# Expert groups of a mixture-of-experts stage: 39 of 256 rows become 32 of 256 and 7 of 128

### What does this kernel compute?

```python
def _moe(x, rw, rb, w1, b1, w2, b2):            # D=256, FF=1024, E=8, K=2
    router_weights = jax.nn.softmax(xf @ rw + rb, axis=-1)
    topw, topi = jax.lax.top_k(router_weights, K)
    topw = jax.nn.softmax(topw, axis=-1)
    combine = jnp.zeros((T, E), xf.dtype).at[jnp.arange(T)[:, None], topi].add(topw)
    h = jax.nn.gelu(jnp.einsum('td,edf->etf', xf, w1) + b1[:, None, :], approximate=False)
    eo = jnp.einsum('etf,efd->etd', h, w2) + b2[:, None, :]
    out = jnp.einsum('etd,te->td', eo, combine)
```

### What was edited?

The 39 groups become 32 slots of 256 rows (pairs) and 7 of 128 (singles); one single follows every four pairs. Each expert gets whole pairs for its rows and singles for what is left; the table works out both kinds and has 19 steps in place of 14, some of several instructions. A single's steps take 128 rows: half the transposes and half the second layer's matmuls, and in the first layer as many matmuls as before with 128 columns each, four of its results to a PSUM bank. The weights are loaded whole for each group. `compact` maps rows over 15 borders in place of 7.

```diff
-ROWS_SORTED = E * REGION + (E - 1) * GROUP
+HALF = GROUP // 2
+PAIRS = 2 * B * S // GROUP
+SINGLES = E - 1
+GROUPS = PAIRS + SINGLES
+EVERY = PAIRS // (SINGLES + 1)
+SLOTS = [slot for i in range(PAIRS) for slot in [i] + ([PAIRS + i // EVERY] if i % EVERY == EVERY - 1 and i < PAIRS - EVERY else [])]
+ROWS_OF = [GROUP if slot < PAIRS else HALF for slot in SLOTS]
...
-        for i in range(14):
-            plan.step("vector", "table", b, "a", i, us=0.3, after=[("table", b, "a", i - 1)] if i else [("run", b, "a")])
+        for i in range(TABLE_STEPS):
+            plan.step("vector", "table", b, "a", i, us=0.4, after=[("table", b, "a", i - 1)] if i else [("run", b, "a")],
+                      takes=[] if i else ["prob"], gives=["prob"] if i == TABLE_STEPS - 1 else [], prob=("prob", "table"))
...
+    bank, n, steps = ("bank", ("group_turn", g)), ROWS_OF[g], FT * ROWS_OF[g] // (2 * S)
+    f = n / GROUP
+    plan.step("tensor", "group_turn", g, "b", us=0.44 * f, after=[("group_load", g, "b")],
+              behind=[("expert", g - 1, "b", 1 if ROWS_OF[g - 1] == GROUP else 0)] if g else [], takes=["bank"], gives=["x"], x=x, bank=bank)
+    plan.step("vector", "group_turned", g, "b", us=0.15 + 0.54 * f, after=[("group_turn", g, "b")], takes=["xt"], gives=["bank"], xt=xt, bank=bank)
+    for i in range(steps):
+        bank = ("bank", ("expert", i, g))
+        plan.step("tensor", "expert", g, "b", i, us=1.73 if n == GROUP else 1.8,
+                  after=[("group_turned", g, "b"), ("w1_load", g, "b")] + ([("expert", g, "b", i - 1)] if i else []),
+                  behind=[("expert_out", g - 1, "b")] if g and i == 1 else [],
...
-            for j in range(2):
-                f = 2 * s.part + j
+            n = S if s.kind == "ff" else ROWS_OF[b]
+            per_bank = 2 * S // n
+            for j in range(per_bank):
+                f = per_bank * s.part + j
                 for kt in range(KT):
-                    ins = pe.matmul(bank[:, 0, j * S:(j + 1) * S], weight[:, kt, f * P:(f + 1) * P], xt[:, kt, :],
+                    ins = pe.matmul(bank[:, 0, j * n:(j + 1) * n], weight[:, kt, f * P:(f + 1) * P], xt[:, kt, 0:n],
                                     start=(kt == 0), stop=(kt == KT - 1))
...
-            for q in range(QT):
+            for q in range(QT if s.kind == "out" else ROWS_OF[b] // P):
                 for kt in range(kts):
                     ins = pe.matmul(bank[:, 0, q * D:(q + 1) * D], heads[:, kt, q * P:(q + 1) * P], weight[:, kt, :],
...
-            for j in range(2):
-                f = 2 * s.part + j
-                ins = act.activation(hidden[:, f, :], bank[:, 0, j * S:(j + 1) * S], ACT.Gelu, bias=b1[:, f:f + 1])
+            n = ROWS_OF[b]
+            per_bank = 2 * S // n
+            for j in range(per_bank):
+                f = per_bank * s.part + j
+                ins = act.activation(hidden[:, f, 0:n], bank[:, 0, j * n:(j + 1) * n], ACT.Gelu, bias=b1[:, f:f + 1])
...
+    elif s.part == 6:
+        v.tensor_tensor(t["pairs"], c["ends"][:, 1:E + 1], c["ends"][:, 0:E], ALU.subtract)
+        ins = v.tensor_tensor(t["passed"], across(c["ends"][:, 1:E + 1], PAIRS), along(c["slots"][:, 0:PAIRS], E), ALU.is_le)
...
+    elif s.part == 8:
+        v.tensor_scalar(t["singles"], t["left"], 0.0, None, ALU.max)
+        ins = v.tensor_tensor(t["passed"], t["passed"], across(t["gap"], PAIRS), ALU.mult)
...
-            expert[b] = sp.value_load(k.owner[0:1, b:b + 1], min_val=0, max_val=E - 1)
+            expert[b] = sp.value_load(k.owner[0:1, SLOTS[b]:SLOTS[b] + 1], min_val=0, max_val=E - 1)
             until.wait_ge(*freed(s, "w1"))
             sp.dma_start(tile(s, "w1"), k.expert_w1[expert[b]]).then_inc(k.own(s), 16)
...
-            sp.dma_start(tile(s, "x"), rows_of(k.sorted_in, first)).then_inc(k.own(s), 16)
+            sp.dma_start(tile(s, "x")[:, 0:n // P, :], rows_of(k.sorted_in, bass.ds(first, n))).then_inc(k.own(s), 16)
```

More of the change, by code:

```diff
@@ L26 @@
 GROUP = S
-GROUPS = 2 * B * S // GROUP + E - 1
+HALF = GROUP // 2
[5 more added lines that the diff above has]
+ROWS_OF = [GROUP if slot < PAIRS else HALF for slot in SLOTS]
 REGION = B * S + GROUP
-ROWS_SORTED = E * REGION + (E - 1) * GROUP
+SPARE = E * REGION + 4 * GROUP
+ROWS_SORTED = SPARE + (SINGLES + 1) * HALF
 CLEAR_AFTER = 13
@@ L518, in first_half @@
     route_steps(plan, b, xt, turned, z)
+TABLE_STEPS = 19
 def route_steps(plan, b, xt, turned, z):
@@ new lines, in expert_steps @@
+    f = n / GROUP
[7 more added lines that the diff above has]
+                  behind=[("expert_out", g - 1, "b")] if g and i == 1 else [],
+                  takes=["bank"] + (["hidden"] if i == 0 else []), gives=["xt", "w1"] if i == steps - 1 else [], xt=xt, w1=w1,
@@ L653, in expert_steps @@
                   hidden=hidden, bank=bank)
-        plan.step("scalar", "gelu", g, "b", f, us=0.87, after=[("expert", g, "b", f), ("b1_load", g, "b")], behind=[("gelu", g, "b", f - 1)] if f else [],
-                  gives=["bank"] + (["b1"] if f == FT // 2 - 1 else []),
+        plan.step("scalar", "gelu", g, "b", i, us=0.87 if n == GROUP else 1.4, after=[("expert", g, "b", i), ("b1_load", g, "b")],
+                  behind=[("gelu", g, "b", i - 1)] if i else [], gives=["bank"] + (["b1"] if i == steps - 1 else []),
@@ L656, in expert_steps @@
                   bank=bank, hidden=hidden, b1=b1)
     bank = ("bank", ("expert_out", g))
-    plan.step("tensor", "expert_out", g, "b", us=7.0, after=[("gelu", g, "b", FT // 2 - 1), ("w2_load", g, "b")],
+    plan.step("tensor", "expert_out", g, "b", us=7.0 * f, after=[("gelu", g, "b", steps - 1), ("w2_load", g, "b")],
               behind=[("expert", g + 1, "b", 0)] if g + 1 < GROUPS else [],
               takes=["bank"], gives=["hidden", "w2"], bank=bank, hidden=hidden, w2=w2)
-    plan.step("vector", "group_sum", g, "b", us=0.69, after=[("expert_out", g, "b"), ("b2_load", g, "b")], takes=["y"],
+    plan.step("vector", "group_sum", g, "b", us=0.15 + 0.54 * f, after=[("expert_out", g, "b"), ("b2_load", g, "b")], takes=["y"],
@@ L686, in tensor_program @@
             until.wait_ge(*freed(s, "bank"))
+            n = S if s.kind == "turn" else ROWS_OF[b]
             for kt in range(KT):
-                for q in range(QT):
-                    ins = pe.transpose(bank[:, 0, kt * S + q * P:kt * S + (q + 1) * P], x[:, q, kt * P:(kt + 1) * P], k.identf)
+                for q in range(n // P):
+                    ins = pe.transpose(bank[:, 0, kt * n + q * P:kt * n + (q + 1) * P], x[:, q, kt * P:(kt + 1) * P], k.identf)
             ins.then_inc(k.own(s), 1)
@@ L779, in tensor_program @@
                 weight = tile(s, "w2")
-                until.wait_ge(*done("gelu", b, "b", FT // 2 - 1))
+                until.wait_ge(*done("gelu", b, "b", FT * ROWS_OF[b] // (2 * S) - 1))
                 until.wait_ge(*done("w2_load", b, "b"))
@@ L891, in as_hidden, with rows_of @@
     return qs.rearrange("p h t -> p (h t)").bitcast(F32).rearrange("p (f t) -> p f t", t=S)
-def rows_of(sorted_rows, first):
-    return sorted_rows[bass.ds(first, GROUP), :].rearrange("(q p) d -> p q d", p=P)
+def rows_of(sorted_rows, rows):
+    return sorted_rows[rows, :].rearrange("(q p) d -> p q d", p=P)
 def scalar_program(act, k, phase):
@@ L979, in scalar_program @@
         elif s.kind == "group_store":
+            n, slot = ROWS_OF[b], SLOTS[b]
+            first = slot * GROUP if slot < PAIRS else PAIRS * GROUP + (slot - PAIRS) * HALF
             until.wait_ge(*done("group_sum", b, "b"))
-            act.dma_start(k.sorted_out[b], tile(s, "y")).then_inc(k.own(s), 16)
+            act.dma_start(rows_of(k.sorted_flat, slice(first, first + n)), tile(s, "y")[:, 0:n // P, :]).then_inc(k.own(s), 16)
         else:
@@ L1015, in vector_program @@
             rows = k.rows.rearrange("p b t k -> p (b t k)")
-            n = rows.shape[1]
-            per_row = lambda x: x.unsqueeze(1).broadcast_to([P, n, E - 1])
+            n, parts = rows.shape[1], 2 * E - 1
+            start, shift = [x.rearrange("p e k -> p (e k)") for x in (k.part_start, k.part_shift)]
+            per_row = lambda x: x.unsqueeze(1).broadcast_to([P, n, parts])
             if s.part == 0:
+                v.tensor_tensor(k.step, shift[:, 1:2 * E], shift[:, 0:parts], ALU.subtract)
                 ins = v.tensor_copy(k.row_f, rows)
             elif s.part == 1:
-                ins = v.tensor_tensor(k.past, k.row_f.unsqueeze(2).broadcast_to([P, n, E - 1]), per_row(k.run[:, 0, 1:E]), ALU.is_ge)
+                ins = v.tensor_tensor(k.past, k.row_f.unsqueeze(2).broadcast_to([P, n, parts]), per_row(start[:, 1:2 * E]), ALU.is_ge)
             elif s.part == 2:
-                ins = v.tensor_tensor(k.past, k.past, per_row(k.gap[:, 0:E - 1]), ALU.mult)
+                ins = v.tensor_tensor(k.past, k.past, per_row(k.step), ALU.mult)
             elif s.part == 3:
@@ L1131, in vector_program @@
             until.wait_ge(*freed(s, "xt"))
```

(112 more changed lines are left out.)

5 lines of the change are left out of this document (2 added, 3 removed).

### What does the profiler show before the change?

How to read it: one execution, slowest core, us unless ns; L and a number is a source line. 1 busy time by engine, 2 the same in 40 slices (tenths; PEclk the granted TensorE clock), 3 DMA queues, 4 the chain that set the end, 5 groups by cost and what they waited for, 6 DMA issues and landing times. The chain is left out here.

```text
span 3080.0 us, 58767 instructions
## 1 busy us (share of the span) xinstructions
PE 2882.7 (94%) x22700; PEld 2320.2 (75%) x22700; DVE 1704.9 (55%) x4064; ACT 1335.1 (43%) x2955; POOL 985.5 (32%) x1103
## 2 busy tenths in 40 slices
PE   6899999999999889985999999979999999999996
PEld 5778787777888767764888888846777777777774
DVE  4655656876665877363100010067667777777564
ACT  3444454555455454341222222234545555555443
POOL 2212324444323444222000000063334454445343
PEclk8999999999999989886999999989999999999998
DMA  9663535576553573734667666374345545464342
GB/s 157 90 88 58 73 50 83 81 113 82 67 79 54 86 113 70 183 57 157 226 213 219 207 193 205 103 140 67 61 71 77 81 82 85 72 85 77 46 53 42
DMA packets 394593, 319.15 MB, mean 104 GB/s; under 512 B 151711, under 2 KB 378271, under 8 KB 394303
## 3 DMA queue, kind: packets, MB, share of 16 engines
q1 hardware_dynamic: 371062, 276.77, 48.6%
q0 software_dynamic: 8272, 23.73, 2.8%
q10 hardware_dynamic: 14981, 14.89, 1.7%
HBM read 134.33 MB, written 37.22 MB: 56 GB/s over the span
## 5 line engine op out<-in xcount | busy, mean ns | idle before, releaser
L944 ACT ACTIVATE a_prob<-a_bank 128x512 f32<-128x512 f32 (+1 forms) x640 | 332.9, 601 | 138.2 <-PE a_bank L740 133.9
L1082 DVE TENSOR_REDUCE a_maxima<-a_bank 128x2 f32<-128x512 f32 (+3 forms) x576 | 338.8, 641 | 75.9 <-PE a_bank L720 74.6
L944 ACT ACTIVATE c_prob<-c_bank 128x512 f32<-128x512 f32 (+1 forms) x512 | 262.9, 600 | 126.6 <-PE c_bank L740 125.9
L969 ACT ACTIVATE b_group_hidden<-b_bank,b_b 128x256 f32<-128x256 f32 x312 | 130.8, 470 | 421.8 <-PE b_bank L802 421.8
L1082 DVE TENSOR_REDUCE c_maxima<-c_bank 128x6 f32<-128x462 f32 (+2 forms) x448 | 263.2, 632 | 42.4 <-PE c_bank L720 42.0
L802 PE MATMUL b_bank<-b_group_xt,b_w 128*128 128x256 f32 x1248 | 284.2, 381 | 0.8 <-DVE b_group_xt L1132 0.8
L786 PE MATMUL b_bank<-b_w,b_group_hidden 128*128 128x256 f32 x1248 | 275.8, 379 | 0.9 <-ACT b_group_hidden L969 0.9
L786 PEld LDWEIGHTS b_bank<-b_w,b_group_hidden 128*128 128x128 f32 x1248 | 237.0, 190 | 33.5 <-ACT b_group_hidden L969 1.3
L802 PEld LDWEIGHTS b_bank<-b_group_xt,b_w 128*128 128x128 f32 x1248 | 235.6, 191 | 32.0 <-DVE b_group_xt L1132 1.2
L847 PE MATMUL a_bank<-a_causal_b,keep_identb 128*128 128x256 bf16 (+1 forms) x768 | 241.2, 314 | 13.5 <-DMA a_qs<-a_shift 9.3
L1137 DVE TENSOR_TENSOR b_group_y<-b_bank,b_b 128x512 f32<-128x512 f32 x39 | 26.9, 691 | 364.4 <-PE b_bank L786 364.4
(11 more groups left out here) (240 smaller groups left out, 6250.7 us busy)
## 6 DMA issues: line engine op xcount, KB each, us to landing
b_w<-in_L_xattn_e_w SPq DMA_DIRECT2D x78, 1024.0 KB, 7.1
a_qs<-a_parts_q SPq DMA_DIRECT2D x384, 128.0 KB, 4.7
c_qs<-c_parts_q SPq DMA_DIRECT2D x288, 128.0 KB, 3.9
a_ks<-a_parts_k SPq DMA_DIRECT2D x192, 128.0 KB, 5.8
c_ks<-c_parts_k SPq DMA_DIRECT2D x96, 128.0 KB, 5.4
b_group_x<-sorted_in SPq DMA_DIRECT2D x39, 256.0 KB, 6.5
sorted_out<-b_group_y ACTq DMA_DIRECT2D x39, 256.0 KB, 5.0
sorted_in<-a_zeros SPq DMA_DIRECT2D x8, 1024.0 KB, 8.7
```

Source lines behind the costliest of these rows:

```text
L944: act.activation(prob[0:rows, first:first + cols], bank[0:rows, 0, 0:cols], ACT.Exp, scale=SCALE).then_inc(k.own(s), 1)
L969: ins = act.activation(hidden[:, f, :], bank[:, 0, j * S:(j + 1) * S], ACT.Gelu, bias=b1[:, f:f + 1])
L1082: v.tensor_reduce(maxima[:, q:q + qn, h:h + n].rearrange("p q h -> p h q"), bank[:, 0, 0:cols].rearrange("p (j q n) -> p j q n", j=n, q=qn ...
```

### How fast was the old version?

| | us |
|---|---|
| time, median of 3 runs (lowest to highest) | 3110.82 (3109.06 to 3114.44) |
| the profiled execution's own time | 3081.85 |
| its span in the profile | 3080.0 |
| TensorE (PE) busy | 2882.7 (94%) |
| VectorE (DVE) busy | 1704.9 (55%) |
| ScalarE (ACT) busy | 1335.1 (43%) |
| GpSimd (POOL) busy | 985.5 (32%) |
| the expert stage in the trace, first matmul to last store issue | about 1438 to 2000 |

### What happened to the run time?

The kernel needs nearly the same time, 0.48% less.

| | before | after |
|---|---|---|
| time, median of 20 runs (lowest to highest), us | 3107.77 (3096.86 to 3118.43) | 3092.28 (3085.35 to 3100.23) |
| ratio, 95% interval | | 0.9952, 0.9940 to 0.9963 |
| the profiled execution's own time, us | 3081.85 | 3088.21 |

The change made the kernel 15.5 us faster; 3074 us had been forecast, from a median of 3110.82 us.

A forecast was written before the change was run, and what follows sets the result against it. TensorE was taken to bound the expert stage, where the change acts. 45 us saved less 7 and 3 us given back made 35 us: 3074 us predicted, with 3062 to 3092.

The forecast's parts named there:

- 45 us less TensorE work in the expert stage: Expert stage: seven groups shrunk to 128 rows each save 6.5 us of TensorE work, 45 us for seven.
- 7 us given back at the short groups: Expert stage: 1 us allowed per short group for the hand-over between its GELU and second layer, 7 us.
- 3 us given back by a longer table: Group table ahead of the expert stage: 14 to 19 steps, about 4 us longer, 3 us given back.
- a short group saves 6.5 us: Expert stage, per short group: second layer 3.5 us less, transposes 0.3 us, first layer 2.7 us.
- The way to a slower kernel: Late short-group weights cancel the 45 us; longer table and attention-end order add 5 to 8: 3117 us; slower 0.04.

The follow-up runs named there:

- second profile of the kernel before: The kernel before run once more with nothing changed, for a second profile next to the others; 3108.68 us in one run.

### Why was the prediction wrong: right in the stage, blind to the placement of the tiles?

The prediction was a sum: 45 us less TensorE work in the expert stage, 7 us given back at the short groups, 3 us given back by a longer table, 35 us gained. The kernel gained 15.5 us (3107.77 to 3092.28 us, ratio 0.9952, 0.9940 to 0.9963).

**Main cause of the outcome: the short groups save 41 us, but the change also moves every large SBUF tile by 96 bytes, and that costs 28 us in the attention phases, above all in the first, whose DMA transfers take longer.** The diff replaces a kept tile of 32 bytes per partition by two of 64 bytes,

```diff
-    k.gap = keep.sb("gap", [P, E])
+    k.part_start, k.part_shift = [keep.sb(n, [P, E, 2]) for n in ("part_start", "part_shift")]
```

and all tiles behind them start 96 bytes later. The kernel before with nothing but 96 unused bytes there took 3132.56 us against 3102.5 us: ratio 1.009 (1.0071 to 1.0109), 28 us. The kernel before in which seven of the 39 groups are computed for 128 of their 256 rows only, with nothing moved, the other half of these groups left uncomputed, and table, loads and stores as they were, took 3065.4 us against 3108.76: ratio 0.9868 (0.9848 to 0.9888), 41 us. The product, 0.9868 x 1.009 = 0.9957, lies within the interval of the change as measured (0.9952, 0.9940 to 0.9963).

The step that failed is the one that wasn't written down: that the attention phases outside the stage stay as they are, a term put at nothing. Against the second profile of the kernel before, the part ahead of the stage's first first-layer matmul went from 1461.6 to 1475.0 us and the part behind the last from 1093.6 to 1101.3: 21.1 us lost, where the stretch between them gained 41.6 us. The order of the instructions on TensorE, ScalarE and GpSimd did stay. The time of the transfers didn't. The work of the main DMA queue (its share of 16 engines times the span) went with the place at which the large tiles start, whichever kernel it was:

| start of the large tiles past a multiple of 256 bytes (later than in the kernel before) | work of the main queue, us | runs |
|---|---|---|
| 0 (128 later) | 1383, 1384 | changed kernel with 32 unused bytes; kernel before with 128 |
| 128 (the same, or 256 later) | 1488, 1497, 1493, 1494 | kernel before, twice; changed kernel with 160 unused bytes; short groups alone |
| 224 (96 later) | 1568, 1566 | changed kernel; kernel before with 96 unused bytes |

A start 256 bytes later left the work where it was in the kernel before (1493 us against 1488 and 1497). From 128 to 224 the kernel before lost 28 us; from 128 to 0 it gained 19 us (3087.66 us against 3108.76, ratio 0.9939, 0.9919 to 0.9960). The eight profiles, one execution each, show it above all in the first attention phase: up to the stage's first first-layer matmul it took 1430.3 and 1445.0 us at 0, 1439.7 to 1461.6 at 128 and 1475.0 and 1478.0 at 224, and TensorE stood idle in it for 134 and 140, 132 to 149, and 157 and 159 us. The part behind the last first-layer matmul took 1095.6 and 1097.9, 1089.4 to 1099.6, and 1101.3 and 1102.7 us. With the 96 unused bytes alone it was 9.1 us longer than in the second profile of the kernel before, 7.6 us of them more busy time of TensorE at a granted clock of 0.967 in place of 0.976; how that comes from the transfers isn't shown.

The mean 1 KB packet that starts in 600 to 1400 us took 91.6 and 92.4 ns at 0, 98.7 to 99.8 at 128 and 104.6 and 106.2 at 224, or about 1 to 1.08 to 1.15; about two thirds of the main queue's bytes there are copies of 128 KB from one SBUF tile to another. In the expert stage, where the main queue loads from HBM into tiles that moved as well, its mean 1 KB packet took 53.1 and 54.1 ns at 0, 52.9 to 53.7 at 128 and 53.3 and 54.2 at 224: no difference. Its 4 KB packets took 165.8 and 167.9, 167.9 to 170.4, and 171.6 and 171.9 ns, at most 4% more. So a moved destination alone lengthened loads from HBM little or not at all. In a copy within SBUF both sides moved together, and which of them pays isn't told apart. (All of these are worked out from the packets' own times in the traces.) The Trainium skill, page "DMA: Bandwidth & Descriptors", section "How a descriptor splits into AXI transactions", says that a descriptor that doesn't start at a multiple of 256 bytes begins with a transaction from the 256-byte boundary below, and that the bytes ahead of its start are fetched unused and cost 32-byte beats. An estimate from that page is 32, 36 and 39 beats for 1 KB at 0, 128 and 224 bytes, or 1 to 1.13 to 1.22. The trace agrees in order for the attention phases, with about two thirds of the increase (1 to 1.08 to 1.15), and not for the 1 KB loads from HBM in the expert stage (52.9 to 54.2 ns at any start).

The other steps, point by point:

- **TensorE bounds the stage, and a short group saves 6.5 us: right.** TensorE's work fell by 46.2 us (24.1 in the second layer, 20.6 in the first, 1.5 in the transposes) where 45 was said. The closeness is in part luck: a 128-column matmul cost 0.122 us where 0.145 was taken, but the first layer's 256-column ones rose from 0.228 to 0.231 us, 3.1 us in all. No wait for weights appeared.
- **7 us given back for the hand-over from GELU to the second layer: wrong place, and the size near by luck.** GELU held nothing up more than before (0.9 us in both). The short group leaves only its transposes between one first layer and the next, and TensorE waits 0.78 us for VectorE's copy at each, 5.5 us more in all. The stage came out 40.8 us shorter.
- **3 us given back by the longer table: it was zero.** The table grew from 4.5 to 7.1 us, 2.6 us where about 4 were taken, but the stage's first weight load follows GpSimd's last scatter of rows by 7.47 or 7.48 us in each of the eight profiles, with either table.
- **The way to a slower kernel was seen in late weights and in another order at the end of the attention: neither came.** The cost that came was in the attention phases' transfers.

What stays open: with the start moved back to 128 bytes past a multiple of 256, the changed kernel took 3073.68 us against 3102.5 (0.9912, 0.9890 to 0.9934), not quite the 0.9868 of the short groups alone, and with the start at a multiple of 256 the two ways stand at 0.9842 (the changed kernel, measured) and 0.9868 x 0.9939 = 0.9808 (the product). If the rest of the change (five constant loads in place of three, the larger clear, the other layout of the stored rows) costs some 10 us, these two say so; but the product for the change as it stands leaves nothing over. The profiles, one execution each, give a hint of where it lies: at 128 the part behind the last first-layer matmul took 1099.6 us in the changed kernel, against 1089.4 and 1093.6 us in the kernel before and 1091.3 us with the short groups alone; at 224 it took 1101.3 us in the changed kernel and 1102.7 us in the kernel before. The cause wasn't settled.

### What carries over to other kernels?

A new or grown small tile moves every tile behind it: before predicting "the rest is unchanged", compare the start addresses of the tiles that DMA copies within SBUF read and write, modulo 256 bytes. Where a kernel's phases wait for such copies, try these tiles at a multiple of 256 bytes; here that was worth 19 us in the kernel before and 49 us (ratio 0.9842) together with the change. Only starts 0, 128 and 224 bytes past one were run. When a change looks smaller than its stage says, look at the work of the DMA queue (its share of the engines times the span) before any story on order or tables.

### What did the hardware show that was not expected?

- Start addresses of SBUF tiles alone moved a 3.1 ms kernel by 28 us one way and 19 us the other, with the same packets and bytes (371062, 276.77 MB) costing 1566 us of the DMA engines with the slower start, 1488 as it was and 1384 with the quicker.
- The cost didn't show on 1 KB packets loaded from HBM: in the expert stage the mean 1 KB packet of the main queue took 52.9 to 54.2 ns at each of the three starts, where in the attention phase it took 91.6 to 106.2 ns and grew with them.
- A float32 matmul with 128 columns followed the next after 0.122 us in the expert stage, against 0.228 us with 256 in the kernel before: a little over half, in spite of a whole weight load for each.
